# Two-layer transformer with routed experts: layer 1's modulation products placed elsewhere in TensorE's order, the gated residual moved from GpSimd to VectorE, and layer 0's gates applied when a token's rows are combined

## What was changed

Six edits in three places.

- PE runs `modulation_columns(1)` between batch 0's and batch 1's gate products, and `modulation_rows(1)` behind the rank, ahead of the placement. ACT's `move_modulation(1)` moves behind the exponential.
- In layer 0 the tables no longer carry the gate: `at_tile` has 24 columns per choice instead of 48, ACT's 16 products are gone, and so is ACT's wait for the gates. The weight is not read back, and ACT writes a tile out with scale 1.0.
- In layer 0 the tables are made in three DVE instructions per batch instead of three per token tile.
- `combine(0, b)` multiplies by the gates: for each pair of token tiles two products by a gate and two products with sum take the place of one sum.
- POOL's four instructions for the residual go, and so does `h_added`.
- DVE does the same four instructions in layer 1 behind the token table and ahead of the expert tiles.

```diff
-                    nc.scalar.activation(yt[:, r, :], ps[6 + off % 2][:, 0:D], ACT.Copy,
-                                         scale=weight[:, bass.ds(i, 1)]).then_inc(y_sb[l], 1)
+                    scale = weight[:, bass.ds(i, 1)] if l == 1 else 1.0
+                    nc.scalar.activation(yt[:, r, :], ps[6 + off % 2][:, 0:D], ACT.Copy, scale=scale).then_inc(y_sb[l], 1)
...
-                    link(nc.vector.tensor_tensor(acc_in[:, 0, rng, :], acc_in[:, 0, rng, :], acc_in[:, 1, rng, :], ALU.add))
+                    if l == 0:
+                        for t in (2 * m, 2 * m + 1):
+                            count(nc.vector.tensor_scalar(acc_in[:, 0, t, :], acc_in[:, 0, t, :], gate[:, t, 0:1], None, ALU.mult))
+                        settle()
+                        for t in (2 * m, 2 * m + 1):
+                            count(nc.vector.scalar_tensor_tensor(acc_in[:, 0, t, :], acc_in[:, 1, t, :], gate[:, t, 1:2],
+                                                                 acc_in[:, 0, t, :], ALU.mult, ALU.add))
+                        settle()
+                    else:
+                        link(nc.vector.tensor_tensor(acc_in[:, 0, rng, :], acc_in[:, 0, rng, :], acc_in[:, 1, rng, :], ALU.add))
...
+                    if l == 0:
+                        c = slice(b * TB * K, (b + 1) * TB * K)
+                        room = ctxden[:, :, :].rearrange("p a c -> p (a c)")[:, b * 192:(b + 1) * 192]
+                        marks = room.rearrange("p (n c) -> p n c", n=TB * K)
+                        link(nc.vector.tensor_tensor(
+                            marks, first[:, c].unsqueeze(2).broadcast_to([P, TB * K, MT[0]]),
+                            iota_t128[:, 0:MT[0]].unsqueeze(1).broadcast_to([P, TB * K, MT[0]]), ALU.is_equal))
...
-
-                    dve.wait_ge(h_added, B)
+                    for b in range(B):
+                        rng = slice(b * TB, (b + 1) * TB)
+                        link(nc.vector.tensor_tensor(tok[:, rng, :], tok[:, rng, :],
+                                                     modbc[:, b, 3, :].unsqueeze(1).broadcast_to([P, TB, D]), ALU.mult))
+                        count(nc.vector.tensor_tensor(x[:, rng, :], x[:, rng, :], tok[:, rng, :], ALU.add))
+                    settle()
```

More of the change, by code:

```diff
@@ L210, in weighed_tile @@
             n = NT * TOPK[l]
-            return at_tile[:, 0:n * 2 * MT[l]].rearrange("p (n a c) -> p n a c", n=n, a=2)
+            return at_tile[:, 0:n * (1 + l) * MT[l]].rearrange("p (n a c) -> p n a c", n=n, a=1 + l)
         acc_in = ptm[:, 0:2 * NT * D].rearrange("p (a t c) -> p a t c", a=2, t=NT)
@@ L616, in _ @@
                         pool.wait_ge(brows_zero, l + 1)
[L617 to L626, removed]
                 def gather(i):
@@ L785, in _ @@
                 K = TOPK[l]
[L786 to L789, removed]
+                if l == 0:
+                    move_modulation(1)
+                else:
+                    act.wait_ge(gate_ready, 1)
+                    act.wait_ge(brows_ready, 48 * 2)
+                for t in range(NT if l == 1 else 0):
+                    act.wait_ge(tile_of, t + 1)
                     v = weighed_tile(l)
@@ L918, in combine @@
                     dve.wait_ge((acc_loaded, sums_loaded)[l][m], 64 if l == 0 else 32)
-                    if l == 1:
-                        dve.wait_ge(h_added, b + 1)
-                    link(nc.vector.tensor_tensor(acc_in[:, 0, rng, :], acc_in[:, 0, rng, :], acc_in[:, 1, rng, :], ALU.add))
+                    if l == 0:
[6 more added lines that the diff above has]
+                        settle()
+                    else:
+                        link(nc.vector.tensor_tensor(acc_in[:, 0, rng, :], acc_in[:, 0, rng, :], acc_in[:, 1, rng, :], ALU.add))
                     link(nc.vector.tensor_tensor(acc_in[:, 0, rng, :], acc_in[:, 0, rng, :],
@@ L1129, in _ @@
                 link(nc.vector.reciprocal(grec[:, :], gsum[:, :]))
-                nc.vector.tensor_tensor(gate[:, :, 0:K], gk, grec[:, :].unsqueeze(2).broadcast_to([P, NT, K]),
-                                        ALU.mult).then_inc(gate_ready, 1)
+                weigh = nc.vector.tensor_tensor(gate[:, :, 0:K], gk, grec[:, :].unsqueeze(2).broadcast_to([P, NT, K]),
+                                                ALU.mult)
+                if l == 1:
+                    weigh.then_inc(gate_ready, 1)
+                else:
+                    count(weigh)
                 dve.wait_ge(rank_ps, l + 1)
@@ L1168, in _ @@
                         count(nc.vector.tensor_copy(slot_u[:, :], slotf[:, 0:NT * K]))
+                    if l == 0:
+                        c = slice(b * TB * K, (b + 1) * TB * K)
[4 more added lines that the diff above has]
+                            iota_t128[:, 0:MT[0]].unsqueeze(1).broadcast_to([P, TB * K, MT[0]]), ALU.is_equal))
+                        count(nc.vector.tensor_tensor(
+                            weighed_tile(0)[:, c, 0, :].rearrange("p (t k) c -> p t (k c)", t=TB),
+                            marks.rearrange("p (t k) c -> p t (k c)", t=TB),
+                            left[:, rng].unsqueeze(2).broadcast_to([P, TB, K * MT[0]]), ALU.mult))
+                        nc.vector.tensor_tensor(
+                            at_p[:, c, :], place[:, c].unsqueeze(2).broadcast_to([P, TB * K, P]),
+                            iota_p.unsqueeze(1).broadcast_to([P, TB * K, P]), ALU.is_equal).then_inc(place_of, TB)
+                        settle()
+                        continue
                     for t in range(b * TB, (b + 1) * TB):
@@ L1177, in _ @@
                             iota_p.unsqueeze(1).broadcast_to([P, K, P]), ALU.is_equal)
[L1178 removed]
+                        dve.wait_ge(tile_of, t + 1)
                         nc.vector.tensor_scalar(weighed_tile(l)[:, c, 0, :], in_tile(l, t), left[:, t:t + 1], None,
@@ L1187, in _ @@
                 dve.wait_ge(placed_ps, l + 1)
-                sums = ps[4][:, 0:2 * MT[l]].rearrange("p (a c) -> p a c", a=2)
+                sums = ps[4][:, 0:(1 + l) * MT[l]].rearrange("p (a c) -> p a c", a=1 + l)
                 w = slice(0, MT[l])
-                count(nc.vector.tensor_copy(weight[:, w], sums[:, 1, :]))
+                if l == 1:
+                    count(nc.vector.tensor_copy(weight[:, w], sums[:, 1, :]))
                 link(nc.vector.tensor_scalar(token_f[:, w], sums[:, 0, :], 0.0, lane[:, 0:1], ALU.is_equal, ALU.mult))
@@ L1509, in _ @@
                     last.then_inc(gate_ps[l], 1)
[L1510 to L1514, removed]
+                    if (l, b) == (0, 0):
+                        modulation_columns(1)
                 pe.wait_ge(chosen_ready, B * (l + 1))
@@ L1526, in _ @@
                 last.then_inc(rank_ps, 1)
+                if l == 0:
+                    pe.wait_ge(wo_read[0], NT // 2)
+                    modulation_rows(1)
                 for t in range(NT):
                     pe.wait_ge(place_of, NT * l + t + 1)
-                    pe.wait_ge(tile_weighed, NT * l + t + 1)
+                    if l == 1:
+                        pe.wait_ge(tile_weighed, t + 1)
+                    w = (1 + l) * MT[l]
                     for n in range(t * K, (t + 1) * K):
-                        last = nc.tensor.matmul(ps[4][:, 0:2 * MT[l]], at_place[:, n * P:(n + 1) * P],
-                                                at_tile[:, n * 2 * MT[l]:(n + 1) * 2 * MT[l]],
+                        last = nc.tensor.matmul(ps[4][:, 0:w], at_place[:, n * P:(n + 1) * P],
+                                                at_tile[:, n * w:(n + 1) * w],
                                                 start=(n == 0), stop=(n == NT * K - 1))
```

4 lines of the change are left out of this document (1 added, 3 removed).

## The program it belongs to

```python
mod = (_silu(L_c) @ L_wmod).reshape(2, 6, 1, -1)      # sa, ca, ga, sb, cb, gb
h = _layernorm(x) * (1 + ca) + sa
x = x + ga * attention(h)                             # 16 heads, causal
h = _layernorm(x) * (1 + cb) + sb
x = x + gb * mixture(h)
# layer 0: 8 experts of width 176, the best 2 per token, silu
#   out = sum over the 2 of gate_k * (silu(h w1 + b1) w2 + b2)
# layer 1: 16 experts of width 256, the best 4, rms norm ahead, clipped swiglu
#   out = h + sum over the 4 of gate_k * (act w2 + b2)
```

## Baseline

| | |
|---|---|
| time, median of 3 runs | 688.21 us (688.04 to 690.91) |
| the profiled execution | 689.88 us, of which the span from first to last instruction is 688.0 us |
| mean granted clock of PE | 0.875 of full speed (full is 2.4 GHz, the lower level 1.2 GHz, which is 0.50) |
| busy: PE, DVE, ACT, POOL | 512.7, 354.0, 246.7, 238.5 us |
| layer 0's routing, on PE | 165.93 to 199.59 us |
| layer 0's expert tiles, on PE | 199.59 to 268.2 us |
| combining and the start of layer 1, until PE's first scores | until 327.31 us |
| layer 1's routing, until PE's first expert tile | 470.76 to 503.15 us |

### Profiler output for the unedited kernel

One profiled execution on the slowest core, in us unless ns is written; L12 is line 12 of the kernel. 1 busy time (PEld: TensorE's weight loads), 2 busy tenths in 40 slices (PEclk: granted clock), 3 DMA queues, 4 the chain that ended last, 5 costly groups with the idle time before them and its releaser, 6 DMA issues.

```text
span 688.0 us, 10117 instructions
## 1 busy us (share of the span) xinstructions
PE 512.7 (75%) x3124; PEld 336.2 (49%) x3125; DVE 354.0 (51%) x832; ACT 246.7 (36%) x546; POOL 238.5 (35%) x236
## 2 busy tenths in 40 slices
PE   4986779977759985080868859873669999999970
PEld 3453446546347773040535436552536666666640
DVE  4447586555452331345585737466934444444434
ACT  1415446641122321030254436531424444444430
POOL 2213130010033321702131430046047777777650
PEclk9999899997557998576898989995689999999995
DMA  7686160272034321324970750373023544444436
GB/s 273 85 99 89 23 127 12 66 288 78 0 123 145 102 84 61 101 42 56 134 110 18 109 215 3 127 320 112 0 62 64 81 77 80 81 76 76 70 45 191
DMA packets 34858, 67.21 MB, mean 98 GB/s; under 512 B 6628, under 2 KB 27572, under 8 KB 33928
## 3 DMA queue, kind: packets, MB, share of 16 engines
q0 software_dynamic: 14496, 31.08, 25.1%
q1 hardware_dynamic: 20040, 35.64, 17.1%
q10 hardware_dynamic: 288, 0.05, 0.0%
HBM read 38.92 MB, written 14.96 MB: 78 GB/s over the span
## 4 chain that ended last, share of the span: by engine, by line
PE 35%; DVE 8%; DMA 6%; ACT 2%; issue 1%; POOL 0%; SPq 0%; POOLq 0%; DVEq 0%; ACTq 0%
PE bank L1564 12%; PE bank L1585 6%; DMA big<-mT 3%; PE bank L1430 2%; PE bank L1381 2%; PE bank L1401 2%; DVE mx L1024 2%; PE bank L1561 2%; PE bank L1546 1%; PE bank L1573 1%; DMA sums<-ptm,token 1%; PE bank L1384 1%; DMA big<-parts 1%; PE bank L1404 1%; PE bank L1304 1%
## 5 line engine op out<-in xcount | busy, mean ns | idle before, releaser
L1024 DVE TENSOR_REDUCE mx<-bank 128x4 f32<-128x512 f32 (+2 forms) x96 | 97.9, 1043 | 74.9 <-PE bank L1384 74.6
L756 ACT ACTIVATE ptm<-bank 128x512 f32<-128x512 f32 x160 | 92.0, 597 | 76.6 <-PE bank L1404 73.1
L1564 PE MATMUL bank<-big,ptm 128*128 x280 | 111.8, 523 | 0.0
L632 POOL DMA_INDIRECT ptm<-token_rows,token x70 | 68.9, 984 | 101.8 <-DVE token L1193 52.3
L1401 PE MATMUL bank<-big 98*128 98x128 bf16 (+3 forms) x256 | 67.0, 312 | 27.7 <-DMA big<-mT 21.6
L1381 PE MATMUL bank<-big 96*128 96x128 bf16 (+3 forms) x256 | 65.0, 319 | 29.1 <-DMA big<-parts 21.9
L641 POOL DMA_INDIRECT sums<-ptm,token x47 | 74.5, 1584 | 31.8 <-ACT ptm L831 30.6
L430 POOL DMA_DIRECT2D big<-parts x72 | 38.5, 542 | 120.0 <-DVE parts L953 64.1
L1585 PE MATMUL bank<-big,ptm 128*128 (+1 forms) x280 | 73.0, 383 | 0.0
L1564 PEld LDWEIGHTS bank<-big,ptm 128*128 128x128 f32 x280 | 51.8, 199 | 26.0 <-issue 23.2
L1235 DVE TENSOR_SCALAR tok<-bank 128x256 f32<-128x256 f32 x47 | 20.0, 424 | 84.6 <-PE bank L1564 84.6
(11 more groups left out here) (173 smaller groups left out, 832.7 us busy)
## 6 DMA issues: line engine op xcount, KB each, us to landing
big<-parts POOLq DMA_DIRECT2D x72, 128.0 KB, 5.5
big<-in_moe_dram SPq DMA_DIRECT2D x1, 6144.0 KB, 18.9
big<-in_moe_dram POOLq DMA_DIRECT2D x1, 4096.0 KB, 16.3
big<-in_moe_dram SPq DMA_DIRECT2D x1, 3456.0 KB, 12.5
big<-parts SPq DMA_DIRECT2D x24, 128.0 KB, 5.0
results<-ptm SPq DMA_DIRECT2D x23, 128.0 KB, 1.7
sums<-zeros SPq DMA_DIRECT2D x2, 1152.0 KB, 7.6
modbc<-modulation_rows SPq DMA_DIRECT2D x2, 1024.0 KB, 9.3
```

The lines of the kernel that those rows point to most:

```text
L632: nc.gpsimd.indirect_dma_start(out=xt[:, i % 4, :], out_offset=None, in_=xs[l][:, :], in_offset=bass.IndirectOffsetOnAxis(ap=token[:, i:i ...
L756: nc.scalar.activation(dst, src, ACT.Exp).then_inc(b_exp[l], 1)
L1024: nc.vector.tensor_reduce(mx[:, g % 2, :].rearrange("p (j i) -> p j i", j=HG)[:, j0:j0 + n, i], a_view(c), AX.X, ALU.max).then_inc(a_max[l ...
L1564: last = nc.tensor.matmul(dst, xtT[:, off % 2, k, :], moe_w1(l, k, e), start=False, stop=(k == KD - 1))
```

## Forecast, written ahead of the run

Layer 1's modulation delays DVE's chain in layer 0's routing; `combine(0, 1)` and a slow cast also count. -8.3 + 1.6 + 0.2 - 1.95 + 0.5 = -7.95 us, against median 688.21: 680.3 us, range 677.6 to 684.2.

## On the chip

The kernel now needs 1.5% less time.

| | before | after |
|---|---|---|
| median, runs in turn on one chip | 689.56 us (688.04 to 691.53, 4 runs) | 680.28 us (679.91 to 680.83, 4 runs) |
| ratio | | 0.9852, 95% interval 0.9819 to 0.9885 |
| profiled execution: time, span, mean clock | 689.88, 688.0, 0.875 | 680.83, 679.0, 0.877 |

The forecast was 680.3 us and faster. Part of the hit is luck: the median of before was 688.21 us when the forecast was made and 689.56 beside the changed kernel, so -7.9 us was forecast and -9.3 measured (by the ratio and its interval 7.9 to 12.5 off). The terms show where the difference lies.

What follows compares the result with a forecast made beforehand.

Steps and rivals of the forecast that it cites:

- 2-column products, +0.2: Layer 0 routing: products end at 165.75, hidden by DVE's late h; taken as 0.2 us, bounds 0 and 0.87.
- Rank, exponential, tables: Layer 0 routing: rank starts at 174.7, DVE restarts at 175.0, tables ready at 180.05 (batch 0) and 183.4 (batch 1).
- Rows and placement, -8.3: PE, layer 0: placement behind the 512-column products, partly at full clock, ends at 186.4 instead of 194.74: -8.3 us.
- all of it fast, DVE's tables the limit: Layer 0 placement all at full clock: ends at 185.25, limited by DVE's tables, -9.5 us.
- the first rival: Layer 0: PE's clock doesn't help the placement, which ends at 189.2: -5.5 instead of -8.3, 683.1 us; 15%.
- Gates in `combine(0, 1)`, +1.6: Second combine, on the path to layer 1's first scores: dearer gate products cost +1.6 us, bounds 1.5 and 1.9.
- Gates in `combine(0, 0)`, +0.2: First combine: covered by DVE's wait for POOL, but stretched POOL gathers cost +0.2 us, bounds 0 and 1.4.
- The cast, -1.95: Layer 1 routing: DVE's 16-element cast no longer waits for POOL's sum, 0.17 us instead of 2.13: -1.95 us.
- Gather of tile 1, +0.5: Layer 1: DVE's residual may hold up POOL's gather of tile 1, +0.5 us, between 0 and 1.2.
- The second rival: DVE shuts POOL out: layer 1's tile 1 gather and four gathers beside `combine(0, 0)` are delayed; 682.2 us, 12%.
- Third and fourth rival: Layer 0 tiles: earlier token table no gain, 688.6 us, 8%; lower clock in tiles makes it slower, 694.5 us, 3%.

Runs made afterwards that it cites:

- the early combine: Changed kernel with `combine(0, 1)` and batch 1's statistics moved right behind batch 0's normalisation on DVE: 673.21 us, ratio 0.9754.
- the added products: Changed kernel with eight unread 512-column products added behind the placement in each layer: 680.04 us, ratio 0.9874.

## Afterwards

### Why the prediction came out right

- **2-column products, +0.2:** 0. The clock stayed full for all of their 1.93 us. That is one draw: in the nine profiles with this place they took 1.93 to 3.38 us, and the slowest cost 0.4 us, within the bounds of the forecast.
- **Rank, exponential, tables:** rank at 174.7 forecast, 176.09 - 1.60 = 174.49 measured; tables ready at 180.05 and 183.4 forecast, 179.83 and 183.04 measured. The instruction costs from nearby shapes held: 0.36, 0.36 and 1.22 us.
- **Rows and placement, -8.3:** mis-sized. I took the clock's tail of 2.8 us behind the rows from before; here it was 5.1 (rows end at 182.10, the 0.61 of the stretch from 187 puts the fall near 187.2). The rows themselves took 5.42 us, not 6.50. So the case "all of it fast, DVE's tables the limit" came true: end at 186.66 - 1.60 = 185.06, forecast for it 185.25. With the first gather it is -9.8, a little beyond the bound of -9.5. In all eight profiles with the rows between rank and placement, the placement kept PE busy for 3.94 to 4.10 us; in the three with the rows ahead of the rank it took 7.02 to 7.38. So the first rival (the placement stays slow) needed only another place for the rows, and its clock costs 1.9 us on the path, where the forecast had 2.8.
- **Gates in `combine(0, 1)`, +1.6:** 1.69. The path to the first scores grew by 2.17; the rest is DVE's wait of 0.49 us behind its first split, since the q, k, v products took 9.61 us (8.93 in before): the clock rose 5.0 us behind their start in place of 3.7 (0.99 on average from 293 to 294; 0.58 from 300 to 301 in before). That the combine is on the path, which I read from POOL's order and PE's wait, is what the early combine shows.
- **Gates in `combine(0, 0)`, +0.2:** -0.2. DVE's wait for POOL shrank from 5.38 to 4.25 us and covered it, and no gather was stretched by more than in before: the slowest of 16 took 1154 ns (1307).
- **The cast, -1.95:** -1.96, undone by the residual on POOL.
- **Gather of tile 1, +0.5:** 0. It took 1.02 us, 0.97 with the residual on POOL, and PE's wait is 1.01 us in the earlier trace rows and above. The second rival falls. The Trainium skill (SBUF — State Buffer, "Who interferes with whom") says that a DVE instruction with two SBUF inputs contends with POOL instructions that read SBUF, and adds, as inferred, that it leaves alone the write side which the making of DMA descriptors needs; I had weighed only the first half. The trace agrees with the second: the indirect DMA hardly felt the residual. The cast that waited 2 us for POOL's sum has one input and is not a case of the first.
- **Third and fourth rival:** the token table's gain went through to the tiles, which took 67.95 us (68.59).

Terms as measured: -9.8 + 2.2 - 0.2 - 1.95 = -9.75, and +0.8 from the stretches that the forecast counts at nothing (+1.60, -0.74, -0.55 and +0.52 above). The forecast of -7.95 was off by 1.5 us in the routing (0.2 of it the columns), 0.5 in the gather, 0.4 in the first combine, and 0.6 the other way in front of the scores.

### What to carry to other kernels

Work that nobody needs yet costs twice when it stands ahead of a hand-over: for its own time, and for what stands behind it on the engine that copies it out. Move it behind the hand-over, into the other engine's reply time, and choose the place by the clock as well: products with many columns directly ahead of many small ones halved the time of the latter here, and with 5 us between the two they did nothing for them. Before an instruction is made dearer, look for idle time of its engine that ends in a wait for someone else: here 8 us stood empty ahead of the combine, and using them took another 7 us off the time.

### What was unexpected of the hardware

- How long the full clock outlasts the 512-column products is no constant: 2.8 us in before, 5.1 in the changed kernel, where PE ran the placement in most of it, and in the kernel with the rows ahead of the rank 4.8 (rows end at 178.06; 0.91 from 182 to 183), where PE was idle most of that time.
- A busy PE can lose its clock. With the added products in layer 0, PE's stretches read (clock behind POOL's busy time)

```profile
184.00:186.00 2.00, 2.00 (x11) 1.02 (x11) 0.87 (x5) 0.00 (x0) 0.00 (x0) 0.72 0.00 0
186.00:188.00 2.00, 2.00 (x3) 0.26 (x2) 1.67 (x8) 0.00 (x0) 1.12 (x2) 0.50 0.00 0
188.00:190.00 2.00, 2.00 (x5) 0.29 (x3) 1.86 (x5) 0.00 (x0) 1.70 (x2) 0.93 0.24 70
```

  The 512-column products had begun at 184.85, right behind the placement at the full clock (PE was busy for 1.05 of the 2 us from 182 to 184), and the clock still fell under them: 0.72 on average from 184 to 186, 0.93 from 188 to 190, so at 0.50 for some 3.4 us.
- Columns hardly count in the placement: its 16 products (32 records) of 24 or 48 columns take 3.94 and 3.98 us at the full clock, 7.02 and 7.38 at the lower one. Each loads a 128x128 table of its own, and at the lower clock PE's weight loads are busy as long as its products (0.85 and 0.85 of the stretch from 183).
